# The first layer's head: second matmul in four column tiles, stack pieces with a semaphore per group

## The chip, the cores and the metric

The kernel runs on one core of a Trainium2 chip. The metric is device time in microseconds of one execution. Before the change it is 22331.49 us, the median of 3 runs (22330.25 to 22333.26).

## What is computed

Two layers on x of 8 images, 8 channels and 256 x 256 pixels, each x + conv(groupnorm(x)). The first is a Fourier neural operator in 4 groups of 10 channels, the second a state-space model on 4 x 4 pixel blocks (the change doesn't touch it). Of the first layer, what matters is its head, the last two lines:

```python
for i in range(4):
    h = spectral_conv(h, sp_w1[i], sp_w2[i]) + gconv1x1(h, w_w[i], w_b[i])
    if i < 3:
        h = gswish(h, betas[i])
h = gswish(gconv1x1(h, fc1_w, fc1_b), betas[3])   # 4 groups: 10 -> 128 channels
return gconv1x1(h, fc2_w, fc2_b)                  # 4 groups: 128 -> 2 channels
```

## The kernel before

The first layer handles one image at a time (8 batches). An image is split in two halves of 128 rows, PIX = 32768 pixels each, and `h` holds both halves of all 40 channels in 80 partitions: group g has partitions 20g to 20g+19, 10 for the upper half (yh = 0) and 10 for the lower (yh = 1). After four spectral layers comes the head.

The head walks over the pixels in 16 units of 2048 columns, a unit in 4 blocks of 512. Three things are done for it.

**Splitting (VectorE, `split_step`, L703 to 719).** The first matmul is to be exact though it runs in bf16. So `h` of a unit is split in three bf16 pieces, in four steps: cast (L712), difference (L714), cast (L716), difference (L718). Pieces 0 and 1 lie in one buffer each (`pieces_h`, part of `wmix`), which the next unit uses again: step 0 of unit u+1 therefore waits until all pieces of unit u have been copied into the stack (`stack_in`, L707).

**Stacking (SyncE, `move`, L243 to 252, and the loop behind it).** A stack has 6 slots of 20 partitions, 120 in all, so that one bf16 matmul adds six products of pieces. SP copies each piece to its slots (3, 2 and 1 of them), for each of the 4 groups: 24 DMAs per unit, 80 KB each (20 partitions of 4096 bytes), slots outside and groups inside. There are two stacks, used in turn. All DMAs count up one semaphore. For the first unit of a batch SP must wait until the last spectral layer is through (`h_written`, L239), since the stack lies on memory that this layer reads.

**Matmuls (TensorE, L383 to 425).** The work is in steps, one per block and group; a unit has 16. `fc1` of a step is two bf16 matmuls (120 rows, 128 columns of weights, 512 pixels), one for each half yh, into two PSUM banks. At the first step of a unit it waits for the whole stack (L385). ScalarE then applies the activation to both banks at once (L516), writing `z` (4 buffers: three in `Gs`, one in `z_last`). `fc2` takes two steps at a time, i-1 and i: for each half and each of the two groups one fp32 matmul with 32 columns of weights (of which 4 give output), into bank 6 or 7, at the column tile of the group:

```python
for yh in range(2):
    for s in (i - 1, i):
        g = s % G
        m = nc.tensor.matmul(PS[QUAD * g:QUAD * (g + 1), 6 + blk % 2, :], w2_s[:, 2 * g + yh, :], ...
                             start=(yh == 0), stop=(yh == 1), tile_position=(0, QUAD * g))
```

So group g's output, both halves, lies in partitions 32g to 32g+3. The order on PE is fc1 two steps ahead: fc1(i+1), fc1(i+2), then fc2(i-1, i). At the end of a unit the first two steps of the next unit thus stand ahead of the old unit's last fc2.

**Residual (VectorE, L721 to 728).** Per block, VectorE adds the output, the bias and the input x. GpSimd loads x in chunks of 2 blocks into two buffers `xr` and stores the result from them, 4 DMAs each way per chunk, one per group (L549, L556). VectorE's order for unit u is: steps 0 and 1 of splitting unit u+1, residual of block 0, steps 2 and 3, residuals of blocks 1, 2 and 3. The order is written out by hand; nothing plans it.

Of the kernel before, what the change touches and what calls it, by code (L numbers as in the profile page):

```python
# [4 lines left out]

F32 = mybir.dt.float32
# [7 lines left out]
G = 4  # L14
SC = 2
# [7 lines left out]
QUAD = 32  # L23
# [8 lines left out]
RCHUNK = 1024  # L32
# [5 lines left out]
SCR = 10240  # L38
HID = 128


def fno_stage(nc, ctx_nb, x, x1, grid, ident, gblk, gnsel, dfty, dftx, invy, invx,
# [4 lines left out]
    with ctx:  # L47
# [127 lines left out]
        piece_ready = sem("piece_ready")  # L175
        stack_in = sem("stack_in")
        w1_raw_in = sem("w1_raw_in")
# [26 lines left out]
        def full(t):  # L204
            return t[tuple([slice(None)] * len(t.shape))]

        @block.sync
        def _(sp):
# [9 lines left out]
            with sp.Fori(0, NB) as b:  # L218
# [22 lines left out]
                sp.wait_ge(h_written, START + (b + 1) * HPB)  # L241

                def move(u, piece):  # L243

                    held = pieces_h[piece] if piece < 2 else piece_last(u)
                    slots = [slot for slot, (hp, _) in enumerate(SLOTS) if hp == piece]

                    sp.wait_ge(piece_ready, b * (NUNIT * 4) + (4 * u + [1, 3, 4][piece]))
                    for slot in slots:
                        for g in range(G):  # L250
                            sp.dma_start(stack[u % 2][SROW * slot:SROW * (slot + 1), g, :],
                                         held[SROW * g:SROW * (g + 1), :]).then_inc(stack_in, 16)

                for piece in range(3):
                    move(0, piece)
                for u in range(1, NUNIT):
# [86 lines left out]
        def _(pe):  # L343
# [3 lines left out]
            with pe.Fori(0, NB) as b:  # L347
# [35 lines left out]
                def fc1(kk, i):  # L383
                    if i % (STEPS // 2) == 0:
                        pe.wait_ge(stack_in, (b * NUNIT + 2 * kk + (i // (STEPS // 2) + 1)) * (len(SLOTS) * G * 16))  # L385

                    pe.wait_ge(z_act, AHEAD + b * (NBLK * G) + kk * STEPS + i - 1)
                    blk, g = (i % (STEPS // 2)) // G, i % G
                    for yh in range(2):
                        m = nc.tensor.matmul(bank([0, 4][i % 2] + yh), w1_s[0:STACK, 2 * g + yh, :],  # L390
                                             stack[i // (STEPS // 2)][0:STACK, g, blk * BLOCK:(blk + 1) * BLOCK],
                                             start=True, stop=True)
                    m.then_inc(z_mm, 1)

                def fc2(kk, i):
# [5 lines left out]
                    pe.wait_ge(z_act, AHEAD + zi + 1)  # L401
                    for yh in range(2):
                        for s in (i - 1, i):
                            g = s % G
                            m = nc.tensor.matmul(PS[QUAD * g:QUAD * (g + 1), 6 + blk % 2, :],  # L405
                                                 w2_s[:, 2 * g + yh, :],
                                                 z[s % ZBUF][:, yh * BLOCK:(yh + 1) * BLOCK],
                                                 start=(yh == 0), stop=(yh == 1),
                                                 skip_group_check=True, tile_position=(0, QUAD * g))
                            if yh == 1:  # L410
                                m.then_inc(z_used, 1)

# [72 lines left out]
        def _(act):  # L485
# [10 lines left out]
            with act.Fori(0, NB) as b:  # L496
# [9 lines left out]
                with act.Fori(0, NLAYER - 1) as l:  # L506
                    act_layer(act, b * NLAYER + l, l, b * HPB + (l + 1) * NPAIR, False)
                act_layer(act, b * NLAYER + (NLAYER - 1), NLAYER - 1, b * HPB + NLAYER * NPAIR, True)
                NBLK = PIX // BLOCK
                with act.Fori(0, NBLK // 2) as kk:  # L510
                    for i in range(2 * G):
                        g = i % G
                        act.wait_ge(z_mm, b * (NBLK * G) + kk * (2 * G) + i + 1)

# [5 lines left out]
        def _(pool):  # L520
            with pool.Fori(0, NB) as b:
# [22 lines left out]
                def load(c):  # L544
                    if c >= 2:
                        pool.wait_ge(x1_out, b * (NRC * G * 16) + (c - 1) * G * 16)
                        stand(pool)
                    for g in range(G):
                        pool.dma_start(xr[c % 2][QUAD * g:QUAD * g + 4, :],  # L549
                                     x_half[b, 4 * g:4 * g + 4, c * RCHUNK:(c + 1) * RCHUNK]).then_inc(xr_in[c % 2], 16)  # L550

                def store(c):
                    pool.wait_ge(x1_done, AHEAD + b * (PIX // BLOCK) + (c + 1) * (RCHUNK // BLOCK))
                    stand(pool)
                    for g in range(G):
                        pool.dma_start(x1_half[b, 4 * g:4 * g + 4, c * RCHUNK:(c + 1) * RCHUNK],  # L556
                                     xr[c % 2][QUAD * g:QUAD * g + 4, :]).then_inc(x1_out, 16)

# [8 lines left out]
        def _(v):  # L567
# [52 lines left out]
            with v.Fori(0, NB) as b:  # L620
# [81 lines left out]
                def split_step(u, step):  # L702
# [3 lines left out]
                    if step == 0:  # L706
                        v.wait_ge(stack_in, (b * NUNIT + u) * (len(SLOTS) * G * 16))  # L707
                    else:
# [80 lines left out]
def fno_weights(fc0_w, fc0_b, w_w, w_b, sp_w1, sp_w2, betas, fc1_w, fc1_b, fc2_w, fc2_b):  # L789
# [12 lines left out]
    for g in range(G):  # L802
        for yh in range(2):
            cols = slice(2 * WID * g + WID * yh, 2 * WID * g + WID * (yh + 1))
            rows[cols] = betas[:, g]
            for i in range(SC):
                w0[QUAD * g + 2 * i + yh, cols] = fc0_w[g, :, i]
                w2[:, 2 * g + yh, 2 * i + yh] = fc2_w[g, i]
                b2[QUAD * g + 2 * i + yh, 0] = fc2_b[SC * g + i]
            w0[QUAD * g + 4 + yh, cols] = fc0_w[g, :, SC]  # L810
# [967 lines left out]
```

## Time and profile before

| | us |
|---|---|
| median of 3 runs | 22331.49 |
| the profiled execution | 22333.93 |
| its span | 22332.4 |
| one batch of the first layer's head, first cast that waits to the last (first batch) | 651.56 to 1042.01 |
| busy in the span: PE, DVE, ACT, POOL | 15688.3, 15462.7, 12745.8, 14584.1 |

The mean granted TensorE clock over the span is 0.782 of full speed. Each row of a timeline gives the start in us from the span's start, the duration, engine and line, operation, output and inputs by name; in brackets the idle time before it and what ended it. SPq and POOLq are the issues of DMAs. A matmul in fp32 shows as two records. `scratch` is the memory in which the stack lies; `wmix`, `h` and `z_last` are where pieces lie, `Gs` and `z_last` where `z` lies.

### The profile page before, as it was taken

What the parts mean: (1) busy time and instruction counts of PE and PEld (TensorE: products, weight loads), DVE (VectorE), ACT (ScalarE), POOL (GpSimd) and SP (SyncE); (2) the same over time, 40 slices, a digit from 0 to 9 for tenths busy, and PEclk for the clock granted to TensorE, in tenths of its full rate; (3) what the DMA queues carried; (4) which work ended last, traced back from release to release, by engine and by line L of the source; (5) the groups of instructions that cost most, each with busy time, mean ns of one, the idle gap of its engine ahead of it and who ended that gap; (6) DMA issues with size and microseconds to landing.
All of it is one profiled execution on the core that took longest, in us unless ns stands there. A gap on an engine that the chain in (4) does not pass through costs nothing.

```text
span 22332.4 us, 308099 instructions
## 1 busy us (share of the span) xinstructions
PE 15688.3 (70%) x79038; PEld 5844.5 (26%) x79038; DVE 15462.7 (69%) x13830; ACT 12745.8 (57%) x17547; POOL 14584.1 (65%) x7856
## 2 busy tenths in 40 slices
PE   7887878787878785666666666666666666666666
PEld 5261626353444431111111111111111111111111
DVE  3323232333223236999999999999999999999999
ACT  4655555555555564555555555555555555555555
POOL 0202021211112125999999999999999999999999
PEclk9998989898989896767777777777677776767767
DMA  0303021212112123455555545555555555555554
GB/s 24 69 17 74 21 68 27 61 35 53 43 43 51 37 59 131 165 165 163 167 163 162 166 162 166 164 163 166 162 165 165 163 167 163 164 165 164 166 164 155
DMA packets 838841, 2651.19 MB, mean 119 GB/s; under 512 B 172440, under 2 KB 208544, under 8 KB 828832
## 3 DMA queue, kind: packets, MB, share of 16 engines
q1 hardware_dynamic: 771488, 2599.19, 37.6%
q0 software_dynamic: 65536, 33.78, 0.8%
q14 instruction: 1411, 11.56, 0.2%
q8 instruction: 406, 6.65, 0.1%
HBM read 2296.23 MB, written 50.59 MB: 105 GB/s over the span
## 4 chain that ended last, share of the span: by engine, by line
DVE 22%; issue 20%; POOL 12%; ACT 4%; DVEq 2%; PE 1%; POOLq 0%; DMA 0%; ACTq 0%; SPq 0%
DVE hs L1597 16%; POOL hc L1546 8%; DVE drive L1586 6%; POOL drive L1555 3%; ACT PSM L1343 1%; ACT L1343 1%; PE PSM L1194 1%; POOL dtx L1565 1%; DVEq L1596 1%; PE PSM L1177 0%; ACT L1451 0%; DVE ta L1620 0%; DVEq L1594 0%; ACT L1422 0%; ACT wm L1454 0%
## 5 line engine op out<-in xcount | busy, mean ns | idle before, releaser
L1597 DVE TENSOR_TENSOR_SCAN hs<-PSM,carry,drive 128x512 f32<-128x512 f32 x8208 | 9927.3, 1262 | 603.7 <-ACT PSM L1343 400.3
L1546 POOL TENSOR_TENSOR hc<-hs,cb 128x1024 f32<-128x1024 f32 x4104 | 9569.2, 2358 | 490.8 <-DVE hs L1597 438.4
L1177 PE MATMUL PSM<-hc,ident_m 64*64 64x512 f32 x32808 | 6414.9, 867 | 4626.8 <-POOL hc L1546 4612.2
L1343 ACT ACTIVATE PSM<-dt_,a_neg 128x512 f32<-128x512 f32 x8208 | 5565.3, 687 | 4062.6 <-DVE hs L1597 3952.9
L1177 PEld LDWEIGHTS PSM<-hc,ident_m 64*64 64x64 f32 x32808 | 1229.7, 171 | 9380.9 <-issue 9373.3
L1555 POOL TENSOR_TENSOR drive<-dtx,bb 128x1024 f32<-128x1024 f32 x1539 | 3629.7, 2358 | 0.0
L1586 DVE TENSOR_TENSOR drive<-PSM,bb 128x1024 f32<-128x1024 f32 x2565 | 3065.2, 1199 | 317.3 <-ACT PSM L1355 254.8
L526 POOL COPY scratch<-wcur 96x2560 f32<-96x2560 f32 (+1 forms) x96 | 289.2, 3031 | 3811.3 <-ACT wcur L453 2991.4
L516 ACT ACTIVATE Gs<-PSF,b1sp,sp_f 128x1024 f32<-128x1024 f32 x1536 | 1793.7, 1201 | 1300.2 <-PE PSF L390 1300.0
L405 PE MATMUL PSF<-Gs,wmix 128*32 128x512 f32 x6144 | 2075.4, 622 | 1.0
L727 DVE SCALAR_TENSOR_TENSOR scratch<-PSF,b_s,scratch 128x512 f32<-128x512 f32 x512 | 384.5, 751 | 2218.3 <-PE PSF L405 2218.3
L337 PE MATMUL PSF<-h,scratch 128*80 128x256 f32 x8192 | 1799.4, 383 | 83.5 <-DVE scratch L692 83.5
L337 PEld LDWEIGHTS PSF<-h,scratch 128*80 128x80 f32 x8192 | 1752.2, 214 | 134.0 <-DVE scratch L692 98.9
L441 DVE COPY scratch<-PSF 128x640 f32<-128x640 f32 x512 | 422.2, 825 | 1904.8 <-PE PSF L277 1904.8
L556 POOL DMA_DIRECT2D x_dram<-scratch x1024 | 541.0, 533 | 1723.5 <-DVE scratch L727 1577.4
L390 PE MATMUL PSF<-scratch,w_s 120*128 120x512 bf16 x4096 | 1145.4, 405 | 586.4 <-DMA scratch<-h 382.1
L549 POOL DMA_DIRECT2D scratch<-in_x_dram x1024 | 556.0, 545 | 1518.6 <-DMA x_dram<-scratch 831.8
L481 ACT ACTIVATE h<-PSF,spb,sp_r 80x1024 f32<-80x1024 f32 x768 | 918.9, 1200 | 372.7 <-PE PSF L337 371.4
L405 PE MATMUL PSF<-z_last,wmix 128*32 128x512 f32 x2048 | 1087.3, 658 | 0.0
L1349 ACT COPY carry<-hs 128x4 f32<-128x4 f32 x2051 | 400.6, 195 | 783.5 <-DVE hs L1597 771.5
L390 PEld LDWEIGHTS PSF<-scratch,w_s 120*128 120x128 bf16 x4096 | 326.9, 100 | 1764.2 <-issue 1512.2
L369 PE MATMUL PSF<-scratch,w_s 128*80 128x512 f32 x1024 | 513.4, 665 | 297.2 <-DVE scratch L649 297.2
(181 smaller groups left out, 13637.3 us busy)
## 6 DMA issues: line engine op xcount, KB each, us to landing
bb<-bc_dram SPq DMA_DIRECT2D x2052, 512.0 KB, 5.0
cb<-bc_dram SPq DMA_DIRECT2D x2052, 512.0 KB, 4.1
scratch<-wmix SPq DMA_DIRECT2D x2560, 80.0 KB
wmix<-in_wsp_dram SPq DMA_DIRECT2D x32, 1200.0 KB, 6.7
scratch<-h SPq DMA_DIRECT2D x480, 80.0 KB
shuf<-x_dram SPq DMA_DIRECT2D x528, 32.0 KB
u<-shuf SPq DMA_DIRECT2D x260, 64.0 KB, 2.7
bc_dram<-bcs SPq DMA_DIRECT2D x65, 256.0 KB, 4.2
```

The source lines that it names most:

```text
L337: m = nc.tensor.matmul(PS[0:CH, PAIR[k % 3] + (yy // 2) % 2, (yy % 2) * H:(yy % 2 + 1) * H], rowW[:, yy, :], h[:, H * yy:H * (yy + 1)], st ...
L390: m = nc.tensor.matmul(bank([0, 4][i % 2] + yh), w1_s[0:STACK, 2 * g + yh, :], stack[i // (STEPS // 2)][0:STACK, g, blk * BLOCK:(blk + 1) ...
L405: m = nc.tensor.matmul(PS[QUAD * g:QUAD * (g + 1), 6 + blk % 2, :], w2_s[:, 2 * g + yh, :], z[s % ZBUF][:, yh * BLOCK:(yh + 1) * BLOCK], s ...
L481: nc.scalar.activation(out, bank(PAIR[k % 3], 2)[0:CH, :], ACT.Silu, scale=sp_r[0:CH, bass.ds(l, 1)], bias=spb[0:CH, bass.ds(l, 1)]).then_ ...
L516: nc.scalar.activation(z[i % ZBUF], bank([0, 4][i % 2], 2), ACT.Silu, scale=sp_f[:, g:g + 1], bias=b1sp[:, g:g + 1]).then_inc(z_act, 1)
L549: pool.dma_start(xr[c % 2][QUAD * g:QUAD * g + 4, :], x_half[b, 4 * g:4 * g + 4, c * RCHUNK:(c + 1) * RCHUNK]).then_inc(xr_in[c % 2], 16)
L1177: m = nc.tensor.matmul(PS[cols, YB + a, :], ident_m[rows, rows], hc[rows, q % 4, dh, :], start=False, stop=False, skip_group_check=True, t ...
L1343: nc.scalar.activation(decay(q, dh), dt_[:, dh, :], ACT.Exp, scale=a_neg[:, q % PAIRS, 2 * (q // PAIRS) + dh:2 * (q // PAIRS) + dh + 1]).t ...
L1546: nc.gpsimd.tensor_tensor(hc[:, q % 4, :, :], hs[:, q % 4, :, :], row_of(cb, q), ALU.mult).then_inc(hc_done, 1)
L1555: nc.gpsimd.tensor_tensor(drive[:, q % 4, :, :], dtx[:, :, :], row_of(bb, q), ALU.mult).then_inc(px_done, 1)
L1586: v.tensor_tensor(drive[:, q % 4, :, :], dtx_p, row_of(bb, q), ALU.mult).then_inc(bx_done, 1)
L1597: v.tensor_tensor_scan(hs[:, q % 4, dh, :], decay(q, dh), drive[:, q % 4, dh, :], carry[:, q, dh:dh + 1], ALU.mult, ALU.add).then_inc(scan ...
```

## The change

The groups are taken in the order 0, 2, 1, 3 (`ORDER`) by fc1, the activation and fc2. fc2 no longer gives each group a column tile: for the pair of steps (i-1, i) its four matmuls go to four tiles, tile 2q + yh, where q is the place in the pair. The first pair of a block, groups 0 and 2, starts the accumulation, and the second, groups 1 and 3, adds to the same partitions of the same bank (its weights stand in other columns, so the sums don't mix). The output's rows, the bias, and the rows of x are rearranged for that.

`stack_in` becomes four semaphores, one per group. fc1 waits, in the first block of a unit, at each step for its group alone. VectorE's step 0 waits for all four. For the first unit of a batch the DMAs are issued by group, those of groups 0 and 1 on SP and those of groups 2 and 3 on ScalarE's queue, after its last activation of the spectral layer; for units 1 to 15 the order of SP's DMAs is as before.

```diff
+ORDER = [0, 2, 1, 3]
...
-        stack_in = sem("stack_in")
+        stack_in = [sem(f"stack_in{g}") for g in range(G)]
...
+        def first_stack(eng, b, g):
+
+            eng.wait_ge(h_written, START + (b + 1) * HPB)
+            stand(eng)
+            eng.wait_ge(piece_ready, b * (NUNIT * 4) + 4)
+            for slot, (piece, _) in enumerate(SLOTS):
+                held = pieces_h[piece] if piece < 2 else piece_last(0)
+                eng.dma_start(stack[0][SROW * slot:SROW * (slot + 1), g, :],
+                              held[SROW * g:SROW * (g + 1), :]).then_inc(stack_in[g], 16)
...
+                first_stack(sp, b, ORDER[0])
+                first_stack(sp, b, ORDER[2])
...
                     for slot in slots:
                         for g in range(G):
                             sp.dma_start(stack[u % 2][SROW * slot:SROW * (slot + 1), g, :],
-                                         held[SROW * g:SROW * (g + 1), :]).then_inc(stack_in, 16)
-
-                for piece in range(3):
-                    move(0, piece)
+                                         held[SROW * g:SROW * (g + 1), :]).then_inc(stack_in[g], 16)
...
                 def fc1(kk, i):
-                    if i % (STEPS // 2) == 0:
-                        pe.wait_ge(stack_in, (b * NUNIT + 2 * kk + (i // (STEPS // 2) + 1)) * (len(SLOTS) * G * 16))
-
+                    blk, g = (i % (STEPS // 2)) // G, ORDER[i % G]
+                    if blk == 0:
+                        pe.wait_ge(stack_in[g], (b * NUNIT + 2 * kk + (i // (STEPS // 2) + 1)) * (len(SLOTS) * 16))
+                        stand(pe)
                     pe.wait_ge(z_act, AHEAD + b * (NBLK * G) + kk * STEPS + i - 1)
...
-                    for yh in range(2):
-                        for s in (i - 1, i):
-                            g = s % G
-                            m = nc.tensor.matmul(PS[QUAD * g:QUAD * (g + 1), 6 + blk % 2, :],
-                                                 w2_s[:, 2 * g + yh, :],
+                    for q, s in enumerate((i - 1, i)):
+                        for yh in range(2):
+                            lo = QUAD * (2 * q + yh)
+                            m = nc.tensor.matmul(PS[lo:lo + QUAD, 6 + blk % 2, :],
+                                                 w2_s[:, 2 * ORDER[s % G] + yh, :],
                                                  z[s % ZBUF][:, yh * BLOCK:(yh + 1) * BLOCK],
-                                                 start=(yh == 0), stop=(yh == 1),
-                                                 skip_group_check=True, tile_position=(0, QUAD * g))
-                            if yh == 1:
-                                m.then_inc(z_used, 1)
+                                                 start=(i % G == 1), stop=(i % G == 3),
+                                                 skip_group_check=True, tile_position=(0, lo))
+                        m.then_inc(z_used, 1)
...
+                first_stack(act, b, ORDER[1])
+                first_stack(act, b, ORDER[3])
...
                     if step == 0:
-                        v.wait_ge(stack_in, (b * NUNIT + u) * (len(SLOTS) * G * 16))
+                        for g in range(G):
+                            v.wait_ge(stack_in[g], (b * NUNIT + u) * (len(SLOTS) * 16))
+                            stand(v)
```

GpSimd's loads and stores keep their number and size (4 DMAs of 4 partitions per chunk each way) and take every second of eight rows of x in place of four neighbouring ones.

## Rows read from the trace of the kernel before

**Rows 1.** The page's costliest groups: busy, mean ns, idle before and its releaser.
```profile
L516 ACT ACTIVATE Gs<-PSF,b1sp,sp_f 128x1024 f32<-128x1024 f32 x1536 | 1793.7, 1201 | 1300.2 <-PE PSF L390 1300.0
...
L390 PE MATMUL PSF<-scratch,w_s 120*128 120x512 bf16 x4096 | 1145.4, 405 | 586.4 <-DMA scratch<-h 382.1
```
**Rows 2.** Timeline inside a unit, PE and ACT, one pair of steps.
```profile
664.77 1.04 PE L390 MATMUL PSF<-scratch,w_s 120*128 120x512 bf16 x4
665.41 2.30 ACT L516 ACTIVATE Gs<-PSF,b1sp,sp_f 128x1024 f32<-128x1024 f32 x2 [0.51 <-PE PSF L390]
665.74 0.62 PE L405 MATMUL PSF<-Gs,wmix 128*32 128x512 f32 x1
...
665.74 0.62 PE L405 MATMUL PSF<-z_last,wmix 128*32 128x512 f32 x1
...
667.58 1.04 PE L390 MATMUL PSF<-scratch,w_s 120*128 120x512 bf16 x4
```
**Rows 3.** Timeline from a unit's cast to the next one's, all engines.
```profile
679.78 1.22 DVE L712 CAST wmix<-h 80x2048 bf16 x1
...
681.03 15.60 SPq L251 DMA_DIRECT2D scratch<-wmix  x20
696.75 2.97 SPq L251 DMA_DIRECT2D scratch<-h  x4
...
702.05 1.03 PE L390 MATMUL PSF<-scratch,w_s 120*128 120x512 bf16 x4 [3.50 <-DMA scratch<-h]
...
703.02 0.90 PE L405 MATMUL PSF<-Gs,wmix 128*32 128x512 f32 x1
...
706.42 1.12 PE L390 MATMUL PSF<-scratch,w_s 120*128 120x512 bf16 x4
706.55 0.75 DVE L727 SCALAR_TENSOR_TENSOR scratch<-PSF,b_s,scratch 128x512 f32<-128x512 f32 x1 [9.98 <-PE PSF L405]
...
707.35 1.22 DVE L712 CAST wmix<-h 80x2048 bf16 x1
```
**Rows 4.** Timeline of DVE: second and last of the first batch's 16 casts.
```profile
651.56 1.23 DVE L712 CAST wmix<-h 80x2048 bf16 x1 [67.86 <-DMA scratch<-z_last]
...
1042.01 1.22 DVE L712 CAST wmix<-h 80x2048 bf16 x1
```
**Rows 5.** Who waited for the stack DMAs of L251, whole span.
```profile
  PE PSF L390: 582.4, 122
```
**Rows 6.** The column transform, 128 rows, four column tiles: timeline, and its durations.
```profile
168.37 1.28 PE L289 MATMUL PSF<-scratch,dftx_s 128*32 128x320 f32 x16
...
L289 PE MATMUL PSF<-scratch,dftx_s x4096: 432/432/458, 168.4 to 7890.0; 128*32 128x320 f32 x196
```
**Rows 7.** Timeline of another unit's edge, in the third batch.
```profile
3049.75 1.03 PE L390 MATMUL PSF<-scratch,w_s 120*128 120x512 bf16 x4 [2.57 <-DMA scratch<-h]
...
3052.70 0.75 DVE L727 SCALAR_TENSOR_TENSOR scratch<-PSF,b_s,scratch 128x512 f32<-128x512 f32 x1 [7.50 <-PE PSF L405]
```
**Rows 8.** POOL's timeline (store, reload of a chunk), and the reload's time to landing.
```profile
691.65 2.09 POOL L556 DMA_DIRECT2D x_dram<-scratch  x4 [3.39 <-DVE scratch L727]
697.21 2.28 POOL L549 DMA_DIRECT2D scratch<-in_x_dram  x4 [3.47 <-DMA x_dram<-scratch]
...
scratch<-in_x_dram POOLq DMA_DIRECT2D x121, 16.0 KB, 2.5
```
**Rows 9.** Timeline of the first unit's stack in the first batch.
```profile
627.90 15.22 SPq L251 DMA_DIRECT2D scratch<-wmix  x20
...
643.23 2.97 SPq L251 DMA_DIRECT2D scratch<-z_last  x4
651.44 1.88 PE L390 MATMUL PSF<-scratch,w_s 120*128 120x512 bf16 x4 [24.88 <-DMA scratch<-z_last]
```
**Rows 10.** Windows: stretch, length, busy of five engines, granted clock, DMA share, GB/s.
```profile
638.00:644.00 6.00, 0.00 (x0) 0.00 (x0) 0.00 (x0) 0.00 (x0) 0.00 (x0) 0.50 0.65 108
...
687.00:693.00 6.00, 6.00 (x27) 1.48 (x26) 2.76 (x2) 4.98 (x5) 2.46 (x6) 1.00 0.60 112
```

## What the change does to the time: the prediction

> **What bounds the kernel now.** I read the page first, its costliest groups: the activation of the head idles 1300 us before it, all behind the first matmul, and that matmul itself idles 586.4 us, most of it behind DMAs into the stack [rows 1]. So two limits are at work, and the averages don't say where. The timeline of one block separates them. Inside a unit PE repeats every 2.81 us (664.77 to 667.58): four bf16 matmuls from 664.77, then at 665.74 the fp32 ones, whose records start two at a time. ACT's two activations take 2.30 us, pitch 1.10 us, and it idles 0.51 us before each two [rows 2]. Inside a unit, PE is the bound and ACT is 0.6 us behind.
>
> The timeline of a unit's edge shows the other limit [rows 3]. It is a closed loop: the cast at 679.78 ends 1.22 us later; SP issues 20 DMAs from 681.03 (15.60 us) and 4 from 696.75 (2.97 us, to 699.72); PE starts the next unit at 702.05, 2.33 us after the last issue; the second matmul of the old unit's last two groups starts behind it at 703.02 and runs at the low of the two clocks (1.2 GHz, records 0.85 us apart where they are 0.43 apart inside a unit) until 706.42; the last residual starts at 706.55, and the next cast, in program order behind it, at 707.35. In sum 1.25 + 15.72 + 2.97 + 2.33 + 0.97 + 3.40 + 0.13 + 0.80 = 27.57 us. Sixteen units make sixteen casts per batch; the first batch's go from 651.56 to 1042.01, 27.9 us each [rows 4]. Four blocks at 5.62 us are only 22.5 us, the rest is waiting. **So the unit's time is the loop's and not PE's**: a faster second matmul inside a unit only lengthens PE's wait, and the wait for stack pieces over the eight batches, 582.4 us in 122 waits [rows 5], is what a gain must come out of.
>
> **The second matmul in four column tiles.** Before, group i-1 and group i each had one tile, and their yh halves followed each other: eight records (two for an fp32 matmul), two abreast, four starts apart by 0.43 us, about 1.8 us. After, the four matmuls of a pair lie in four tiles, so two starts of 0.43 us: about 0.95 us with its edges. That four column tiles with 128 rows really run abreast is seen at the column transform: 16 records of 432 ns, 6.9 us in sum, lie within 1.28 us [rows 6]. The accumulation of the other two groups into the same bank adds no instruction, and the counts on z_used and x1_done stay the same. PE then needs 0.97 + 0.95 = 1.92 us per pair, ACT 2 x 1.10 = 2.20; I take 2.25, ACT the bound, 0.56 less than 2.81.
>
> Where this counts: (a) at the edge of a unit, where the second matmul stands in the loop at the low clock, 3.40 becomes 1.70; (b) in the last unit of a batch, where no loop follows: 7 pairs x 0.56 = 3.9 us. In the other units it goes into the wait.
>
> **One semaphore per group.** SP's order for units 1 to 15 is unchanged: the last slot's four DMAs are issued for groups 0, 1, 2, 3, 0.74 us apart (2.97 / 4). PE now starts with group 0 (2.23 us earlier than group 3) and then takes group 2 (0.74 us earlier); the second matmul needs only these two steps ahead of it. In the loop's own time, from the cast: group 0 lands at 1.25 + 15.72 + 0.71 + 2.33 = 20.0, group 2 at 21.5. Step 0 is covered, step 1 takes 0.49 at the full or 0.85 at the low clock, against landing at 22.27 and 0.97 for both steps before. So the second matmul starts at 22.35 where it started at 23.24: 0.9 us earlier. Will the clock be low? PE will have idled longer than now, since its pairs are shorter. After 3.50 us of idling it fell during this burst [rows 3]; at another edge, after 2.57 us, it stayed up, and there residual follows first matmul by 2.95 us in place of 4.50 [rows 7]. So I take low: 0.9 + 1.7 = 2.6 us per loop, T = 25.0. High would be 23.9 (step 1 at 0.49, second matmul 0.86), 3.7 less.
>
> Loops: 14 from cast to cast and one more edge before the last unit, 15 x 8 = 120. 120 x 2.6 = 312 us; last units 8 x 3.9 = 31 us.
>
> What else could become late? All 24 pieces, which the cast now waits for with four waits on four semaphores, have landed at 22.3, before the residual at 24.2: hidden, and the added waits are passed while the 0.75 us residual runs (uncovered, six instructions at the 0.05 us that now lie between residual and cast, 0.3 us per loop, 36 us in all). PE's extra waits and increments, four per unit, lie in its slack. The residual's input chunks: POOL stores from 691.65 (2.09 us), reloads from 697.21 (2.28 us), landing 2.5 us [rows 8], some 10.4 us per chunk. A chunk is wanted again one chunk later, at 13.5 us for the second one (three blocks of 4.5) and later for the first, so it is hidden; without the loop's stall, at 9.0 us per two blocks, it would be the next bound. Its DMAs keep count and size; only the rows they take are two apart.
>
> **The first unit of a batch.** Today SP issues all 24 from 627.90 to 646.20, PE starts at 651.44, 5.24 us behind the last issue, not 2.33 [rows 9]: here the transfers, 23.5 us for 24, run slower than the issue. Half of them move to ACT's queue, behind its last activation of the layer, and ahead of its first of the head: 12 x 0.74 = 8.9 us of issuing in which ACT has nothing else that could run, as the first group is ready only by then. Bounds: if nothing but issue counted, all would be there 8.9 + 2.33 after 627.90, at 639.1, a gain of 12.3 us; if the transfers keep the whole rate, 0. DMA share in this stretch is 0.65, against 0.60 in the steady one, while moving no more (108 and 112 GB/s) [rows 10]. That speaks for partial saturation; the interleaved groups go to different rows, which speaks for some gain. I take 7, somewhat over the middle: 8 x 7 = 56 us. It shifts the first cast that waits, so it is a gain of the whole chain.
>
> The Trainium skill, DMA: Bandwidth & Descriptors, section Why a DMA increments its semaphore by 16 and not by 1, says that a hardware-queue DMA whose outer dimension is 20 runs on ten engines only, the lowest-numbered ten, whichever of the two queues it is on. The share near 10/16 agrees. By that rule the second queue adds no engine, and the 56 us would be 0.
>
> **Sum.** Against the profiled execution's own 22333.93 us (span 22332.4): 312 + 31 + 56 = 399 us less, 21935. The median of the runs, 22331.49, is 2.4 us lower; forecast 21935 us.
>
> **Rivals.**
> 1. The transfers of the first unit are bound by the engines that move them and not by who issues them, and two queues move 24 in the same 23.5 us: 343 us less, 21990 us. For it: share 0.65 and the 5.24 us tail. Against: only that packets to different rows may go faster. 20%.
> 2. The clock stays up at the edges: 120 x 3.7 + 31 + 56 = 531, 21800 us. For it the edge of rows 7; against it the longer idling. 10%.
> 3. The change does not do what it says at the edge: the four tiles gain nothing there (loading weights, or the two steps' landings later than reckoned), and only the 0.9 us are left: 108 + 0 to 56, 22170 to 22225 us. Against it rows 6. 10%.
> 4. Slower: the clock stays low through the whole head. A pair then costs PE twice 1.92 = 3.8 us, a unit 8 x 3.8 = 30.7 against 27.6 now; 128 units x 3.1 = +397, less 56: about 22670 us. It decides as soon as a pair is over 27.6 / 8 = 3.45 us. Against: PE is busy 86% of a pair at the full clock, and more if it falls, and it holds the full clock today between edges. 5%.
> 5. Gains and unseen costs (issue on ACT slower than on SP, the waits) cancel: within 0.2%. 3%.
>
> The forecast itself has 52%. Faster than 0.2% (45 us, about what a measurement of this kernel can tell from no change): 0.92; within: 0.03; slower: 0.05. The range 21780 to 22190 takes in rivals 1 and 2 and the near end of 3, and leaves out 3's far end, 4 and 5.
>
> **What would show it.** The second matmul's records should start four abreast and end within 0.95 us, 1.8 at the low clock. Casts of one batch should be 25.0 us apart; 23.9 speaks for rival 2, over 26.5 for rival 3. ACT should run without the 0.51 us gaps inside units. PE's waits for stack DMAs should grow per unit to some 4 to 6 us, since the loop and not PE sets the time; were they gone, I have the bound wrong. At the start of the head, PE should wait until 635 to 640 where it waits until 651.44 now, and the next cast come by 644; at 651 rival 1 holds. The granted clock should be full in the inside of units; at a half throughout, rival 4 holds. The second layer must be unchanged.

## The result, and the profile after

The changed kernel takes 22186.97 us (median of 4 runs, 22183.45 to 22207.24) against 22332.38 us before: a ratio of 0.9936, interval 0.9924 to 0.9949, or 145 us less. The forecast was 21935 us, 399 us less. The direction came out and the size didn't: the gain is a little over a third of the one forecast, and the time stands just inside the upper end of the range.

Cut at landmarks of VectorE's timeline (the cast with which a unit's splitting begins, the last residual of a batch, the first and the last scan of the second layer), the two profiled executions add up like this:

| stretch, us, all 8 batches | before | after | difference |
|---|---|---|---|
| up to the first cast of each batch | 4353.1 | 4357.5 | +4.4 |
| first cast to second (first unit's stack) | 603.7 | 565.8 | -37.9 |
| second cast to last, 14 loops a batch | 3092.2 | 2900.2 | -192.0 |
| last cast to last residual | 387.9 | 341.9 | -46.0 |
| to the first scan of the second layer | 205.6 | 204.3 | -1.3 |
| **first scan to last scan, second layer** | 13676.0 | 13798.6 | **+122.6** |

So the first layer gained 271.5 us up to its last residual, and the second layer, of which no line was changed, gave 122.6 us of them back. These are the rows of the scan, with first and last start at their end; before:

```profile
L1597 DVE TENSOR_TENSOR_SCAN hs<-PSM,carry,drive x8208: 1249/1257/1285, 8642.5 to 22318.5; 128x512 f32<-128x512 f32 x196
```

after:

```profile
L1618 DVE TENSOR_TENSOR_SCAN hs<-PSM,carry,drive x8208: 1256/1269/1298, 8369.5 to 22168.1; 128x512 f32<-128x512 f32 x196
```

**The head.** The page's groups of after that answer to [rows 1] (idle time last):

```profile
L530 ACT ACTIVATE Gs<-PSF,b1sp,sp_f 128x1024 f32<-128x1024 f32 x1536 | 1786.4, 1203 | 1064.3 <-PE PSF L403 1035.9
L403 PE MATMUL PSF<-scratch,w_s 120*128 120x512 bf16 x4096 | 1381.1, 431 | 944.5 <-DMA scratch<-h 670.8
```

The first matmul idles more than before (944.5 in place of 586.4 us): PE has become faster than the stack. Who waited for the DMAs of units 1 to 15 says it too, beside the 582.4 us of [rows 5], in which the first units are included:

```profile
  PE PSF L403: 670.8, 187
```

Inside a unit the timeline of after shows the second matmul in two starts, 0.45 us apart, four records at each, where [rows 2] have four starts with two:

```profile
757.42 3.40 ACT L530 ACTIVATE Gs<-PSF,b1sp,sp_f 128x1024 f32<-128x1024 f32 x3
757.98 0.62 PE L418 MATMUL PSF<-Gs,wmix 128*32 128x512 f32 x2
757.99 0.62 PE L418 MATMUL PSF<-z_last,wmix 128*32 128x512 f32 x2
758.43 0.60 PE L418 MATMUL PSF<-Gs,wmix 128*32 128x512 f32 x2
758.44 0.60 PE L418 MATMUL PSF<-z_last,wmix 128*32 128x512 f32 x2
```

ACT's activations follow each other without the 0.51 us: it is the bound inside a unit. At the unit's edge, the loop of [rows 3] reads as follows in after (all engines, from one cast to the next; the first row's last bracket is new):

```profile
750.79 1.22 DVE L733 CAST wmix<-h 80x2048 bf16 x1 [0.44 <-issue]
752.04 15.05 SPq L266 DMA_DIRECT2D scratch<-wmix  x20
...
767.21 2.97 SPq L266 DMA_DIRECT2D scratch<-h  x4
770.52 1.03 PE L403 MATMUL PSF<-scratch,w_s 120*128 120x512 bf16 x2 [4.60 <-DMA scratch<-h]
...
772.01 1.03 PE L403 MATMUL PSF<-scratch,w_s 120*128 120x512 bf16 x2 [0.47 <-DMA scratch<-h]
772.98 1.07 PE L418 MATMUL PSF<-Gs,wmix 128*32 128x512 f32 x2
...
774.84 1.13 PE L403 MATMUL PSF<-scratch,w_s 120*128 120x512 bf16 x4
775.01 0.75 DVE L748 SCALAR_TENSOR_TENSOR scratch<-PSF,b_s,scratch 128x512 f32<-128x512 f32 x1 [10.59 <-PE PSF L418]
776.21 1.22 DVE L733 CAST wmix<-h 80x2048 bf16 x1 [0.45 <-issue]
```

The two first steps now start apart (770.52 and 772.01), each with its own group, and the cast starts 0.45 us after the residual has ended. This is one loop. The mean over the 112 loops from cast to cast, cut at the same instructions, is what the argument below goes by, with the kernels of the experiments beside it:

| mean us | before | after | tiles only | pieces only | early waits | early waits, order |
|---|---|---|---|---|---|---|
| cast to SP's first issue | 1.25 | 1.25 | 1.25 | 1.25 | 1.24 | 1.24 |
| to the first issue of the last slot | 15.73 | 15.48 | 15.44 | 15.95 | 15.56 | 15.41 |
| to step 0 on PE | 5.45 | 3.65 | 5.24 | 3.01 | 3.33 | 3.31 |
| to step 1 | 0.66 | 1.36 | 0.80 | 1.80 | 1.46 | 0.97 |
| to the second matmul | 0.83 | 0.95 | 0.96 | 0.74 | 0.95 | 0.97 |
| to the residual | 2.92 | 2.01 | 1.93 | 3.05 | 2.02 | 1.98 |
| to the next cast | 0.77 | 1.20 | 0.77 | 1.20 | 0.67 | 0.67 |
| **loop** | 27.61 | 25.89 | 26.40 | 27.01 | 25.23 | 24.54 |

**The second layer.** The list of waits of VectorE in after, from the first layer's end on, has a line that grew from before (us in total, times, longest). Before:

```profile
DVE drive L1586 <- issue: 31.1, 21, 2.7
```

after:

```profile
DVE drive L1607 <- issue: 170.6, 66, 3.3
```

The engine waited for nothing that the profile shows. In the timeline the stall stands once in an iteration of VectorE's loop over two chunks, right behind the loop's head, between the first two drive products:

```profile
8605.58 1.22 DVE L1607 TENSOR_TENSOR drive<-PSM,bb 128x1024 f32<-128x1024 f32 x1 [0.85 <-DVE hs L1618]
8609.22 1.23 DVE L1607 TENSOR_TENSOR drive<-PSM,bb 128x1024 f32<-128x1024 f32 x1 [2.42 <-issue]
```

What stands between them is a semaphore wait and a register instruction. There are 64 iterations, and 55 of them have a gap of over 1 us there, 152 us in sum; before, none has.

### The profile page after: what moved, and what is told of

It reads as the page before. It is cut to its first block, busy times and chain, and to the rows that moved or that the text cites. A ratio compares the mean times of both kernels' runs of the same rounds, so it can differ in the third digit from the quotient of the medians.

```text
span 22181.9 us, 309219 instructions
## 1 busy us (share of the span) xinstructions
PE 15082.6 (68%) x79038; PEld 5555.7 (25%) x79038; DVE 15451.9 (70%) x13830; ACT 12729.9 (57%) x17547; POOL 14619.7 (66%) x7856
## 4 chain that ended last, share of the span: by engine, by line
DVE 23%; issue 21%; POOL 10%; ACT 5%; DVEq 2%; PE 1%; POOLq 0%; ACTq 0%; DMA 0%; SPq 0%
DVE hs L1618 16%; POOL hc L1567 7%; DVE drive L1607 6%; POOL drive L1576 3%; ACT PSM L1364 2%; ACT L1364 1%; POOL dtx L1586 1%; DVEq L1617 1%; PE PSM L1215 1%; PE PSM L1198 0%; ACT L1472 0%; DVEq L1615 0%; DVE ta L1641 0%; ACT L1443 0%; ACT wm L1475 0%
## 5 line engine op out<-in xcount | busy, mean ns | idle before, releaser
L403 PE MATMUL PSF<-scratch,w_s 120*128 120x512 bf16 x4096 | 1381.1, 431 | 944.5 <-DMA scratch<-h 670.8
L575 POOL DMA_DIRECT2D x_dram<-scratch x1024 | 593.0, 585 | 1409.8 <-DVE scratch L748 1282.0
L418 PE MATMUL PSF<-Gs,wmix 128*32 128x512 f32 x6144 | 1200.8, 650 | 5.3 <-ACT z_last L530 5.3
L403 PEld LDWEIGHTS PSF<-scratch,w_s 120*128 120x128 bf16 x4096 | 262.2, 102 | 2455.1 <-issue 1096.0
L290 PE MATMUL PSF<-ident_s,h 80*128 80x80 f32 x8192 | 642.8, 236 | 43.5 <-ACT h L493 33.4
```

Of the source, the lines that this page charges most:

```text
L290: m = nc.tensor.transpose(bank(PAIR[t % 3] + xh)[:, CH * i:CH * (i + 1)], h[0:CH, x0:x0 + HALF], ident_s[0:CH, 0:CH])
L418: m = nc.tensor.matmul(PS[lo:lo + QUAD, 6 + blk % 2, :], w2_s[:, 2 * ORDER[s % G] + yh, :], z[s % ZBUF][:, yh * BLOCK:(yh + 1) * BLOCK], s ...
```

## Experiments

Each was run beside the kernel before, and is judged by its ratio to that; the stretches come from its profiled execution. "Place" is the number, from 0 and counted in the built program, of the first instruction of VectorE's second layer. It is 223 before, and 231 after: each of the two places in the program with a wait for the stack has four instructions more. Other things changed too (three more semaphores, a DMA queue on ScalarE, PE's and SP's programs), so this came first.

**1. The kernel before, with eight more instructions on VectorE.**

```diff
+            for _ in range(8):
+                stand(v)
```

`stand` is one semaphore increment; the eight stand between the two layers.

> The kernel before with one addition: eight semaphore increments on VectorE, once, between the first and the second layer. The changed kernel has eight instructions more in VectorE's program ahead of the second layer (four at each of two places), and its second layer, unchanged in text, took 122.6 us longer from the first scan to the last (13676.0 to 13798.6 us), with a new gap of 2.68 us before the drive product's wait, 54 times. Theory A (the place of VectorE's second-layer code in its instruction stream costs the time): the second layer takes 13799 us here, with the gap, and the run 22332 + 120 = 22450 us. Theory B (ScalarE's new DMA queue or the three more semaphores cost it): unchanged, 22332 us.

Measured: ratio 1.006 (1.0043 to 1.0077), 22442.06 us. The scan's row, and then the line of waits of VectorE in the second layer:

```profile
L1599 DVE TENSOR_TENSOR_SCAN hs<-PSM,carry,drive x8208: 1253/1259/1284, 8616.4 to 22414.7; 128x512 f32<-128x512 f32 x196
```

```profile
DVE drive L1588 <- issue: 167.9, 70, 3.5
```

13798.3 us from first to last scan, where after has 13798.6. Eight instructions that run once make 8208 scans end 122 us later. The queue on ScalarE and the semaphores, absent here, are out.

**2. The changed kernel, with 120 more, 128 in all.** (As above with 120.)

> The changed kernel with 120 semaphore increments on VectorE, once, between the two layers: VectorE's second-layer code then lies 128 instructions from where it lay in the kernel before, 8192 bytes if one is 64 bytes, the size of the packets on the instruction queues. Theory A: the gap is gone, second layer 13676 us, the run 22187 - 120 + some 6 us for the increments = 22070 us. Theory B: 22190 us.

Measured: ratio 0.9886 (0.9869 to 0.9902), 22052.02 us. The same two rows:

```profile
L1620 DVE TENSOR_TENSOR_SCAN hs<-PSM,carry,drive x8208: 1253/1259/1285, 8348.7 to 22018.8; 128x512 f32<-128x512 f32 x196
```

```profile
DVE drive L1609 <- issue: 19.5, 11, 2.5
```

Second layer 13670.1 us, and no gap between two drive products any more. The change's own worth is 1.1%, and 0.5% of it had been hidden.

**3. Tiles only.** One semaphore, the first stack from SP alone in the old order; VectorE at place 223.

```diff
-                    if blk == 0:
-                        pe.wait_ge(stack_in[g], ... * (len(SLOTS) * 16))
-                        stand(pe)
+                    if i % (STEPS // 2) == 0:
+                        pe.wait_ge(stack_in, ... * (len(SLOTS) * G * 16))
```

> The change without its semaphores and without the issue by group: second matmul in four column tiles, one stack semaphore, stack of the first unit from SP alone. Cast to cast, my account of the loop: the second matmul at the edge 1.86 in place of 3.40 us, nothing else changes: 27.6 - 1.5 = 26.1 us, or 26.3 if the clock falls earlier; first unit 75.5 us as before; last unit 3.7 us less. First layer 8437 - 112 x 1.5 - 8 x 5.2 = 8227 us. If rather the group waits carry the gain: 27.4 and 8400. Second layer under theory A as in the kernel before (VectorE's program is not shifted) 13676, under theory B's semaphores and queue also 13676: run 22120.

Measured: ratio 0.9929 (0.9912 to 0.9945), 22149.36 us; loop 26.40, first cast to second 75.5 us a batch, second layer 13670.0, first layer 8259 us (the first up to its last residual). Its ratio can't be told from that of the changed kernel as it stands (0.9936), though it holds half of the change: what it lacks in the first layer it keeps in the second, since VectorE's program is not shifted. The edge:

```profile
754.52 1.89 PE L392 MATMUL PSF<-scratch,w_s 120*128 120x512 bf16 x4 [6.54 <-DMA scratch<-h]
...
756.34 1.07 PE L407 MATMUL PSF<-Gs,wmix 128*32 128x512 f32 x2
```

After 6.54 us of idling the four first matmuls run at the low clock from the start: 1.82 us to the second matmul in place of 0.97 at 702.05 in [rows 3]. Part of what the four tiles give at the edge goes to that: in the mean over the loops 1.76 us lie between step 0 and the second matmul, in place of 1.49.

**4. Pieces only.** Semaphores, order of groups and first stack as in the change, the second matmul as before.

```diff
-                    for q, s in enumerate((i - 1, i)):
-                        for yh in range(2):
-                            lo = QUAD * (2 * q + yh)
+                    for yh in range(2):
+                        for s in (i - 1, i):
+                            g = ORDER[s % G]
```

> The change without the four column tiles: semaphores per group, groups in the order 0, 2, 1, 3, first stack by group on SP and ScalarE, the second matmul two tiles at a time as before. My account of the loop: the second matmul starts 0.7 us earlier, the four waits cost 0.4 us, landings are as they were: 27.6 - 0.3 = 27.3 us. First unit 70.8 us in place of 75.5. First layer 8437 - 112 x 0.3 - 38 - 8 x 0.3 = 8363 us. If the group waits carry the gain of the loop: 26 us and 8220. Second layer: slow under either theory, 13799; run 22380.

Measured: ratio 1.0014 (1.0005 to 1.0024), 22344.03 us; loop 27.01, first cast to second 70.3 us, first layer 8325 us, second layer 13794.5 us (place 231). This half alone is slower than before, and not by what it does but by where it moves VectorE's code.

**5. The first stack from SP alone, still by group.** As 2, with

```diff
-                first_stack(sp, b, ORDER[0])
-                first_stack(sp, b, ORDER[2])
+                for g in ORDER:
+                    first_stack(sp, b, g)
...
-                first_stack(act, b, ORDER[1])
-                first_stack(act, b, ORDER[3])
```

> The kernel of the run with 120 increments, but the first unit's 24 stack DMAs all on SP, by group in the order 0, 2, 1, 3; no DMA on ScalarE. If the second queue brings the first unit's gain (in the changed kernel 70.7 us from the first cast to the second in place of 75.5, with ScalarE's 12 issues taking 13.4 us where SP's 12 took 12): back to 75 us, 8 x 4.5 = 36 us slower than with it. If the transfers are the bound and the order by group brings it: 71 us, no change. Loops 25.8, second layer 13670 us as with 120 increments.

Measured: 22055.33 us, ratio 0.9874 (0.9858 to 0.9891); 71.6 us from first cast to second, 70.7 with the second queue, 75.5 before. The order by group brings 3.9 of the 4.8 us and the second queue 0.9, some 7 us in all, not much more than the 4 us by which this stretch differs between the kernel before and run 1, which have the same code there (603.7 and 599.6 us). Why the queue brings little stands in the times of issue and arrival, as means over the eight batches. SP alone has issued all 24 after 18.3 us; the cast comes 5.6 us behind the last issue in the kernel before, and 2.0 us behind it in this run. With both queues all are issued after 13.2 us, though each engine issues more slowly than SP alone does (its first six take 6.4 us on SP and 5.8 on ScalarE, against 4.6), and the cast comes 6.2 us behind the last. So the order by group lets the transfers keep up with one engine's issuing, and with two engines issuing they are the limit again. The changed kernel, second batch (in the first, the cast comes 17.0 us behind the first issue, in the other seven 19.5 to 20.0):

```profile
1642.28 5.09 SPq L216 DMA_DIRECT2D scratch<-wmix  x5
1647.40 1.22 SPq L216 DMA_DIRECT2D scratch<-z_last  x1
...
1642.27 4.15 ACTq L216 DMA_DIRECT2D scratch<-wmix  x5
1646.45 1.51 ACTq L216 DMA_DIRECT2D scratch<-z_last  x1
...
1653.80 1.24 ACTq L216 DMA_DIRECT2D scratch<-z_last  x1
...
1662.12 1.22 DVE L733 CAST wmix<-h 80x2048 bf16 x1 [63.69 <-DMA scratch<-z_last]
```

SP alone:

```profile
629.65 3.90 SPq L216 DMA_DIRECT2D scratch<-wmix  x5
633.60 0.71 SPq L216 DMA_DIRECT2D scratch<-z_last  x1
...
647.34 0.71 SPq L216 DMA_DIRECT2D scratch<-z_last  x1
...
650.05 1.22 DVE L731 CAST wmix<-h 80x2048 bf16 x1 [64.23 <-DMA scratch<-z_last]
```

**6. VectorE's four waits ahead of the last residual.** As 2, with the waits for the stack of unit u+1 moved, and 118 increments for 120.

```diff
-                    for k in range(1, UNIT // BLOCK):
+                    for k in range(1, UNIT // BLOCK - 1):
                         residual(u, k)
+                    stacked(u + 2)
+                    residual(u, UNIT // BLOCK - 1)
...
```

`stacked` holds the four waits; it takes the place of those in `split_step`, and the first two units' waits stand ahead of the loop.

> The kernel of the run with 120 increments, with VectorE's four waits for the stack moved ahead of the last residual of the unit before, where all pieces have landed some 2 us earlier; VectorE's length is kept so that its second layer lies on the same place. In the changed kernel 0.44 us lie between residual and cast, 0.05 before. If the waits are in the loop: 25.8 - 0.4 = 25.4 us from cast to cast, 45 us faster. If they are hidden anyway (my prediction's claim): 25.8, no change.

Measured: 22062.99 us, ratio 0.9877 (0.986 to 0.9893), no faster than 2; yet the loop is 25.23 us in place of the 25.78 of run 2, and the first layer 48 us shorter. The cast now overlaps the residual's end:

```profile
777.48 0.75 DVE L749 SCALAR_TENSOR_TENSOR scratch<-PSF,b_s,scratch 128x512 f32<-128x512 f32 x1 [10.45 <-PE PSF L418]
778.14 1.21 DVE L729 CAST wmix<-h 80x2048 bf16 x1
```

The second layer took it back, 13743.6 us. I had meant to keep the place and had missed it by one: it is 352, where run 2 has 351.

**7. As 6, and SP's DMAs of each slot in the order 0, 2, 1, 3.**

```diff
-                        for g in range(G):
+                        for g in ORDER:
                             sp.dma_start(stack[u % 2]...
```

> As the one with the early waits, and SP issues each slot's four DMAs in the order in which the groups are used, 0, 2, 1, 3, for all units. The second step's group is then issued 0.74 us earlier. Account of the loop: step 1 starts 0.74 earlier but not before step 0 is through (0.5 to 1.0 us after its start, and it waits 1.5 now): 0.5 to 0.74 us less per loop, 24.8 us. If PE's start is not what the loop hangs on: 25.4.

Measured: 21962.79 us, ratio 0.9831 (0.9815 to 0.9847); loop 24.54. Step 1 now starts 0.97 us behind step 0, in place of 1.46.

```profile
740.83 0.60 PE L403 MATMUL PSF<-scratch,w_s 120*128 120x512 bf16 x2 [4.47 <-DMA scratch<-h]
...
741.96 1.01 PE L403 MATMUL PSF<-scratch,w_s 120*128 120x512 bf16 x2 [0.53 <-DMA scratch<-h]
```

**8. The kernel before, with 64 increments.**

> The kernel before with 64 semaphore increments on VectorE between the layers, half of 128. With 8 of them the second layer took 13798 us, with a stall of 2.5 us once per iteration of its loop; with a total shift of 128 none. If the stall belongs to some places of the code alone, and 64 is none of them: 13670 to 13676 us. If every shift but a multiple of 128 brings it: 13798 us.

Measured: 22299.56 us, ratio 0.9986 (0.9976 to 0.9995); second layer 13648.6 us. Nothing is lost at this place, and some 27 us are won.

**9. As 7, at the place of 8** (53 increments in place of 118; place 287).

> The kernel with early waits and SP's order 0, 2, 1, 3, with 53 increments between the layers in place of 118: the first instruction of VectorE's second layer is then its 288th, as in the kernel before with 64 increments, where the second layer took 13649 us. With 118 it was the 353rd, one behind the place of the run with 120 increments (352nd, 13670 us), and the second layer took 13750 us. If the place alone decides: 13649 us, the run 21963 - 100 = 21863 us. If something else in the early waits costs the 75 us: 21960.

Measured: 21838.82 us, ratio 0.9792 (0.9778 to 0.9805), the fastest kernel here.

```profile
L1625 DVE TENSOR_TENSOR_SCAN hs<-PSM,carry,drive x8208: 1249/1257/1285, 8185.9 to 21823.3; 128x512 f32<-128x512 f32 x196
```

Second layer 13637.4 us. Run 7 and this one differ in 65 semaphore increments that are executed once.

**10. The kernel before, with one increment.**

> The kernel before with one semaphore increment on VectorE between the layers. Second layer's first instruction of VectorE: 225th, where before it is the 224th. If the place counts modulo 128, this is the place of the two kernels with early waits (353rd), which have 55 stalls of 3.7 us before a scan: second layer 13745 us, run 22332 + 70 = 22400 us. If those 75 us come from the early waits themselves: 13676, run 22332 us.

Measured: 22373.37 us, ratio 1.0028 (1.0018 to 1.0038); second layer 13737.2 us. One instruction costs 61 us, and the stall has moved: not between the first two drive products behind the loop's head, but between the second of them and the scan behind it.

```profile
8867.02 2.35 DVE L1588 TENSOR_TENSOR drive<-PSM,bb 128x1024 f32<-128x1024 f32 x2 [0.99 <-DVE hs L1599]
8870.91 2.46 DVE L1599 TENSOR_TENSOR_SCAN hs<-PSM,carry,drive 128x512 f32<-128x512 f32 x2 [1.54 <-POOL hc L1548]
```

The profile names GpSimd here, but VectorE's own register instruction ahead of the scan ran at 8868.48, and the scan started 2.4 us later. It is not to be confused with a wait of 4.11 us before another scan, put down to ScalarE, that stands 64 times in this kernel and 64 times in the kernel before as well; the "55 stalls of 3.7 us" of the expectation took that one for the stall. What run 10 and runs 6 and 7 have more than the kernel before is an idle time of 1.4 to 1.6 us (mean) per turn.

**The ten together.**

The last column is the idle time of VectorE a few instructions behind the loop's head, as a mean over 55 turns, and where it stands. (At the head itself all the kernels idle for 1.0 to 1.1 us.)

| place of VectorE's second layer | kernels | first scan to last, us | stall |
|---|---|---|---|
| 223 | before; 3 | 13676.0; 13670.0 | 0.3 to 0.4 us, before the second of two scans |
| 224 | 10 | 13737.2 | 1.4 us, before the first of these scans |
| 231 | after; 1; 4 | 13798.6; 13798.3; 13794.5 | 2.7 to 2.8 us, between drive products |
| 287 | 8; 9 | 13648.6; 13637.4 | none |
| 351 = 223 + 128 | 2; 5 | 13670.1; 13670.5 | 0.4 us, before the second of two scans |
| 352 = 224 + 128 | 6; 7 | 13743.6; 13750.5 | 1.5 to 1.6 us, before the first of these scans |

To within 11 us the time goes by the place and by nothing else that differs, and at the two places tried again 128 instructions later it repeats. In the built programs the instruction in front of which the stall stands is number 329 in the changed kernel and in run 10, and 457 = 329 + 128 in runs 6 and 7, though it is another instruction in each. In the kernel before, number 329 is the second of two scans in a row, and the stall is there too, partly covered by the first scan, which is running: 0.4 us of idling are left in the mean, 1.1 in the turn shown.

```profile
8881.08 1.27 DVE L1597 TENSOR_TENSOR_SCAN hs<-PSM,carry,drive 128x512 f32<-128x512 f32 x1
8883.44 1.28 DVE L1597 TENSOR_TENSOR_SCAN hs<-PSM,carry,drive 128x512 f32<-128x512 f32 x1 [1.09 <-ACT PSM L1343]
```

At 287 the numbers 329 and 457 lie ahead of the loop and farther inside it, and from the first drive product to the sixth scan a turn takes 9.3 us, in place of 9.75 before: over 55 turns that is 25 of the 27 us which run 8 wins.

That it is the fetching of instructions shows in the packets of the instruction queue, 8192 bytes each. In the stall at 8606.8 us one starts 0.5 us after the stall's start, at 8607.32, and VectorE's next instruction follows it by 1.75 us. That distance returns: 1.7 to 1.8 us lie between such a packet's start and the instruction numbered 329 in 51 of 55 turns after, in 49 of run 10 and in 44 of the kernel before, and 457 in 54 of run 6. For the second of the two scans in run 8, where it has another number, it is 3 of 55. The trace doesn't say which engine a packet is for, nor why the packet is asked for so late; that a block ends ahead of number 329 is inferred. The Trainium skill, Runtime: NRT & Kernel Launch, section Instruction fetch mechanics, says that each engine's sequencer refills its instruction memory in blocks by its own DMA queue, and that a taken branch out of the blocks held stalls until the target is fetched. The trace agrees: the first instruction behind the branch starts 2.8 us or more after it in nearly every turn, before and after, most of it covered by scans that still run. By that section of the Trainium skill the blocks are 16 KiB or 256 instructions, and the cost of crossing from one into the next is mostly hidden; the places measured here repeat at 128 instructions, and the crossing close behind the loop's head leaves VectorE idle for up to 2.8 us, so for this loop the measurement decides.

## Why the prediction was wrong

**The step that failed first: what is not on the path was taken to cost nothing.** The prediction asked of the added waits only whether they are hidden in time, and ended with "the second layer must be unchanged". The eight instructions that they put into VectorE's program shifted all that follows it, and the second layer lost 122.6 us: nearly half of the 248 us by which the forecast missed (399 less the 151 between the two profiled executions). No rival had this mechanism. Runs 1 and 2 show it from both sides.

**The term of the second matmul in the loop was mis-sized.** It was set at 1.70 us for each of 120 edges, from one edge, [rows 3], where it took 3.40 and the residual followed its start by 3.53 us. Over all 112 loops of the kernel before the mean of that interval is 2.92 us, so a part of the edges ran wholly or partly at the full clock, as the one of [rows 7] did. After, it is 2.01. The saving is 0.91 us, in place of 1.70. I had weighed the clock for the kernel after, and not for the mean of before. A mean over the loops, and not one specimen, was to be had from the same trace.

**The start of the second matmul came out right in its size.** Predicted 0.9 us earlier. From the last slot's first issue to the second matmul before has 5.45 + 0.66 + 0.83 = 6.94 us and after 3.65 + 1.36 + 0.95 = 5.96, 0.98 less. That the difference fits is in part luck, since two of its parts were off and nearly cancel. Before, the two steps take 1.49 us in the mean, reckoned 0.97. After, step 0 starts 3.65 us after the issue, reckoned 3.04 (0.71 + 2.33), and step 1 at 5.01, reckoned 4.53: the groups' DMAs land later than 2.33 us behind their own issue, group 0's at 3.36 us in the mean, and PE starts 0.3 us behind the landing. With the pieces alone they land at 2.68 us and step 0 starts at 3.01; there SP issues the slots before 0.5 us more slowly, so that from SP's first issue step 0 comes at nearly the same time in both (19.13 and 18.96 us). It looks as if the transfers set that time; no run tests it.

**"Hidden" was false of the waits.** Priced at nothing, with 0.3 us as the cost without cover. From residual to cast it is 1.20 in place of 0.77, 0.43 us per loop, 48 us over 112. The claim was that they are passed while the residual runs; they are not, being in program order behind it and taken only after it. Run 6 puts them ahead of it and gets 0.53 back.

**The loop in sum:** predicted 2.6 us less (25.0), measured 1.72 less (25.89). 0.98 from the start, 0.91 from the second matmul, 0.25 from SP issuing a little faster, less 0.43 for the waits.

**First unit:** predicted 56 us, measured 37.9, inside its bounds of 0 and 98. The main reason given was the wrong one. Two queues bring 0.9 us a batch, and the order by group 3.9 (run 5), of which the prediction says only that different rows speak for some gain. In the old order four DMAs in a row write the same 20 partitions, in the new one each writes the next slot. Windows of 12 us behind the first issues show 105 GB/s in the kernel before and 120 with SP alone by group, at shares of 0.58 and 0.53; before:

```profile
629.00:641.00 12.00, 0.00 (x0) 0.00 (x0) 0.00 (x0) 0.00 (x0) 4.00 (x8) 0.61 0.58 105
```

SP alone (run 5):

```profile
631.00:643.00 12.00, 2.07 (x4) 0.27 (x4) 0.00 (x0) 2.28 (x2) 3.69 (x8) 0.58 0.53 120
```

The DMA engines are less busy and move more. Whether it is the target partitions or those read (in the new order the same 20 several times in a row) no run separates. The Trainium skill's rule that the prediction cited (DMA: Bandwidth & Descriptors, section Why a DMA increments its semaphore by 16 and not by 1), by which a second queue adds no engine, agrees with the 0.9 us and with a share of 0.61 while both queues issue (1643 to 1655 us). Rival 1 is half right: not the queues but the transfers were the limit; a different order loosens it.

**Last edge and last unit:** predicted 2.6 + 3.9 = 6.5 us a batch, 52 us in all; measured 46.0.

**Rivals.** The low clock through the whole head (4) did not come: a window in the middle of a unit (752 to 770 us) has 0.95 of full clock. The four column tiles work (against 3): run 3 gains 1.2 us per loop by them. The casts at 25.9 us are between my 25.0 and the 26.5 from which I said that rival 3 speaks.

## What to carry to other kernels

Count the instructions that a change adds to each engine's program, not only those on the path: in a kernel with loops of hundreds of instructions, eight that run once moved a later, untouched stage by 0.9%. So a change should be compared at an equal place, or at a few, before its worth is read (here 1.1% and not 0.6%); the kernel before was itself not at the best of them. When a loop is closed by a chain through several engines, price each link by its mean over all iterations, most of all where the clock has two levels. And waits belong ahead of the last operation that they may precede; behind it they cost 0.4 us in each turn.

## What the runs showed of the hardware that I had not expected

- VectorE's second layer takes between 13637 and 13799 us, by the place of its code, and the two places tried again 128 instructions later gave the same. Between places 223 and 224 lie 61 us. The stall stands once in nearly each turn of a loop of some 540 instructions, and leaves VectorE idle for between 0.3 and 2.8 us in the mean, by what is running when it begins; at place 287 it does not stand there.
- An issue takes longer while another engine issues too: the first six take 6.4 us on SP and 5.8 on ScalarE in the mean, against 4.6 on SP alone. Whether the engines slow each other or the transfers hold both back is open.
- The order of small DMAs matters at equal size and number: 24 transfers of 80 KB take 23.7 us from the first issue to the cast behind them when four in a row have the same target partitions and read different ones (627.90 to 651.56, [rows 4, 9]), and 20.4 us, which is SP's issuing and a landing, when each writes other ones than the one before (629.65 to 650.05, run 5).
